# A second block that adds in place, with one list buffer per tile and a reordered list of operations

### Which function is being tuned?

```python
x = x + xattn(layernorm(x), ctx, ctx, mask, w_q, w_k, w_v, w_o)   # 16 heads of 16, rope
x = x + ffn(layernorm(x), ...)

def ffn(h):                    # h: S=4, B=512, H=256; attention runs over the 4 rows of S
    qkv = layernorm(h, ln1) @ qkv_weight.T              # 16 heads, 4 key/value heads
    attn = causal_softmax(q @ k.T / 4) @ v              # 4 x 4 scores per head and column
    hidden = h + attn @ proj_weight.T
    y = layernorm(hidden, ln2)
    top_probs, top_idx = top_k(softmax(y @ router_weight.T), 2)      # of 8 experts
    moe = sum over the two: top_prob * (gelu(y @ w1[e]) @ w2[e])     # 256 -> 512 -> 256
    return hidden + moe
```

### What does the change do?

The sum `h` of each tile is made in the rows of x that were loaded or computed (`xt`), after these have been stored to the output, so it needs no buffers of its own and `keep` waits for its tile's store instead of the addition of two tiles before. The stores of tiles 0 and 1 are issued earlier. `lists` has four buffers, and the waits for `scatter` of two tiles before are gone. The scheduler's urgency gets a term per kind (`favour`), a smaller weight of the tile's number and a smaller slack. The load of the exponential's table that follows a second-normalisation `root` stands behind the `n2`, `twin` or first `full2` that comes before the next operation that needs a table. `SEAM` is 4 and 8 in place of 12 and 16 for its last two entries.

```diff
-SEAM = {GROUPS: 4, GROUPS + 1: 7, GROUPS + 2: 12, GROUPS + 3: 16}
+SEAM = {GROUPS: 4, GROUPS + 1: 7, GROUPS + 2: 4, GROUPS + 3: 8}
...
+    favour = {"ao": 3, "gates": 20, "full2": -8, "T": -5, "moments": 12, "v0": -20, "ids": 5, "rank": -20, "exps": 3, "twin": -12, "rn": 12, "stats": -20, "firstd": 5, "shares": -20, "top": -8, "score": 8, "keep": 3, "T2": 3, "place": 5, "hadd": -12, "qkv": -3, "router": -8, "aout": 20, "mix": 5, "rates": -20, "again": 3, "proj": 5, "first": -8, "res": -8, "yout": 20, "root": -20}
...
-        add(("keep", j), ("rates", 0 if j > 0 else -1), ("res", j - 2), ("n2", j - 2), ("qkvout", j, B - 1))
+        add(("keep", j), ("rates", 0 if j > 0 else -1), ("qkvout", j, B - 1))
...
-        add(("n2", j), ("rn", j), ("scatter", j - 2))
+        add(("n2", j), ("rn", j))
...
-        add(("ids", j), ("rn", j), ("scatter", j - 2))
+        add(("ids", j), ("rn", j))
...
-        return to_end[i] - 6 * i[1]
+        return to_end[i] - 1 * i[1] + favour.get(i[0], 0)
...
-    began = listed(0.6)
+    began = listed(0.3)
...
-    hs = [sb(f"h{i}", [P, B, D]) for i in range(2)]
-    lists = [sb(f"lists{i}", [P, 2, B, WIDE]) for i in range(2)]
+    lists = [sb(f"lists{i}", [P, 2, B, WIDE]) for i in range(QT)]
+    hs = [xv[:, :, j, :] for j in range(QT)]
...
+    LOAD_BEHIND = [("n2", j) for j in range(QT)] + [("twin", j) for j in range(QT)] + [("full2", j, 0) for j in range(QT)]
...
         for i, (name, dst) in enumerate((("wqkv", qkvw), ("wproj", projw))):
             sp.dma_start(dst, io[name].rearrange("(k p) n -> p k n", p=P)).then_inc(small_in[i], 16)
+            sp.dma_start(sum_rows[i], xv[:, :, i, :]).then_inc(x_out[i], 16)
...
-        for j in range(QT):
-            sp.dma_start(sum_rows[j], xv[:, :, j, :]).then_inc(x_out, 16)
+        for j in range(2, QT):
+            sp.dma_start(sum_rows[j], xv[:, :, j, :]).then_inc(x_out[j], 16)
...
-                pool.dma_start(sum_rows[j], hs[j % 2][:, :, :], accum_op=ALU.add).then_inc(sum_out[j], 16)
+                pool.dma_start(sum_rows[j], hs[j][:, :, :], accum_op=ALU.add).then_inc(sum_out[j], 16)
...
+        load_after = {}
+        for item in tabled:
+            later = mine[mine.index(item) + 1:]
+            soon = later[:next((n for n, i in enumerate(later) if i in tabled), len(later))]
+            chain = [i for i in soon if item[0] == "root" and i in LOAD_BEHIND]
+            load_after[chain[-1] if chain else item] = item
...
-                if j > 1:
-                    act.wait_ge(*by_act("n2", j - 2))
-                    act.wait_ge(sum_out[j - 2], 16)
+                act.wait_ge(x_out[j], 16)
+                if j == 0:
+                    act.wait_ge(*by_dve("firstd", 0))
...
-                if j > 1:
-                    act.wait_ge(*by_pe("T2", j - 2, KC - 1))
-                    act.wait_ge(scattered[j - 2], 16 * 8)
```

More of the change, by code:

```diff
@@ L1170, in second_block @@
     first_in, const_in, router_in, small_in = sem("lncol_in"), sem("const_in2"), sem("router_in"), [sem("wqkv_in"), sem("wproj_in")]
-    expert_in, x_out = sem("expert_in"), sem("x_out")
+    expert_in, x_out = sem("expert_in"), [sem(f"x_out{j}") for j in range(QT)]
     sum_out = [sem(f"sum_out{j}") for j in range(QT)]
@@ L1227, in _ @@
         sp.dma_start(lncol[:, :, :], io["lncol"]).then_inc(first_in, 16)
+        sum_rows = out.rearrange("(s t p) d -> t p s d", s=B, p=P)
         for i, (name, dst) in enumerate((("wqkv", qkvw), ("wproj", projw))):
             sp.dma_start(dst, io[name].rearrange("(k p) n -> p k n", p=P)).then_inc(small_in[i], 16)
+            sp.dma_start(sum_rows[i], xv[:, :, i, :]).then_inc(x_out[i], 16)
         for tile, name in ((iota, "iota"), (base[0], "region"), (below.bitcast(mybir.dt.uint16), "below"), (every.bitcast(mybir.dt.uint16), "every"), (steps39, "steps39"), (lane, "lane"), (turns, "turns")):
@@ L1234, in _ @@
         sp.dma_start(router[:, :, :], io["router"].rearrange("(k p) n -> p k n", p=P)).then_inc(router_in, 16)
-        sum_rows = out.rearrange("(s t p) d -> t p s d", s=B, p=P)
-        for j in range(QT):
-            sp.dma_start(sum_rows[j], xv[:, :, j, :]).then_inc(x_out, 16)
+        for j in range(2, QT):
+            sp.dma_start(sum_rows[j], xv[:, :, j, :]).then_inc(x_out[j], 16)
         for e in range(E_ - 2):
@@ L1260, in _ @@
                 pool.wait_ge(*by_dve("hadd", j, 1))
-                pool.wait_ge(x_out, 16 * QT)
-                pool.dma_start(sum_rows[j], hs[j % 2][:, :, :], accum_op=ALU.add).then_inc(sum_out[j], 16)
+                pool.wait_ge(x_out[j], 16)
+                pool.dma_start(sum_rows[j], hs[j][:, :, :], accum_op=ALU.add).then_inc(sum_out[j], 16)
             elif item[0] == "scatter":
@@ L1269, in _ @@
                         pool.indirect_dma_start(list_dram, bass.IndirectOffsetOnAxis(rows_to[:, j, i, s:s + 1], 0),
-                                                lists[j % 2][:, i, s, :].bitcast(U32), None).then_inc(scattered[j], 16)
+                                                lists[j][:, i, s, :].bitcast(U32), None).then_inc(scattered[j], 16)
     @block.scalar
@@ L1280, in load_table_for_next @@
                     nc.scalar.activation(tiny[:, tabled.index(item):tabled.index(item) + 1], ident[:, 0:1], ACT.Sqrt if comes == "root" else ACT.Exp)
+        mine = [item for item in order if item[0] in ON_ACT]
+        load_after = {}
[4 more added lines that the diff above has]
+            load_after[chain[-1] if chain else item] = item
         for item in order:
@@ L1290, in _ @@
                     nc.scalar.activation(std[:, :], varc[:, :], ACT.Sqrt).then_inc(act_done, 1)
-                if r > 0:
-                    load_table_for_next(item)
             elif kind == "first":
@@ L1332, in _ @@
                 j = item[1]
-                if j > 1:
-                    act.wait_ge(*by_act("n2", j - 2))
-                    act.wait_ge(sum_out[j - 2], 16)
+                act.wait_ge(x_out[j], 16)
+                if j == 0:
+                    act.wait_ge(*by_dve("firstd", 0))
                 for s in range(B):
-                    last = nc.scalar.activation(hs[j % 2][:, s, :], xv[:, s, j, :], ACT.Identity, scale=rate1[:, j, s:s + 1], bias=shift1[:, j, s:s + 1])
+                    last = nc.scalar.activation(hs[j][:, s, :], xv[:, s, j, :], ACT.Identity, scale=rate1[:, j, s:s + 1], bias=shift1[:, j, s:s + 1])
                 last.then_inc(act_done, 1)
@@ L1341, in _ @@
                 act.wait_ge(*by_dve("rn", j))
-                if j > 1:
-                    act.wait_ge(*by_pe("T2", j - 2, KC - 1))
-                    act.wait_ge(scattered[j - 2], 16 * 8)
                 for s in range(B):
-                    last = nc.scalar.activation(lists[j % 2][:, 0, s, 0:D], hs[j % 2][:, s, :], ACT.Identity, scale=rstd[:, s:s + 1], bias=shift[:, s:s + 1])
+                    last = nc.scalar.activation(lists[j][:, 0, s, 0:D], hs[j][:, s, :], ACT.Identity, scale=rstd[:, s:s + 1], bias=shift[:, s:s + 1])
                 last.then_inc(act_done, 1)
@@ L1350, in _ @@
                 act.wait_ge(*by_act("n2", j))
-                nc.scalar.activation(lists[j % 2][:, 1, :, 0:D], lists[j % 2][:, 0, :, 0:D], ACT.Copy).then_inc(act_done, 1)
+                nc.scalar.activation(lists[j][:, 1, :, 0:D], lists[j][:, 0, :, 0:D], ACT.Copy).then_inc(act_done, 1)
             elif kind == "full2":
@@ L1360, in _ @@
                 nc.scalar.activation(logits[:, :, :], logits[:, :, :], ACT.Exp).then_inc(act_done, 1)
-                load_table_for_next(item)
+            if item in load_after:
+                load_table_for_next(load_after[item])
     @block.vector
@@ L1451, in _ @@
                 dve.wait_ge(*by_act("keep", j))
-                half = hs[j % 2][:, 2 * i:2 * i + 2, :].rearrange("p s d -> p (s d)")
-                last = nc.vector.tensor_tensor(half, proj_bank[:, :], half, ALU.add)
+                half = hs[j][:, 2 * i:2 * i + 2, :]
+                last = nc.vector.tensor_tensor(half, proj_bank[:, :].rearrange("p (s d) -> p s d", s=2), half, ALU.add)
             elif kind == "stats":
@@ L1457, in _ @@
                 for s in pair:
-                    step(nc.vector.bn_stats(stats[:, s, :], hs[j % 2][:, s, :]))
+                    step(nc.vector.bn_stats(stats[:, s, :], hs[j][:, s, :]))
                 settle()
@@ L1479, in _ @@
                     dve.wait_ge(const_in, 16 * 9)
-                if j > 1:
-                    dve.wait_ge(scattered[j - 2], 16 * 8)
-                last = nc.vector.tensor_copy(lists[j % 2][:, :, :, D].bitcast(U32), tokid[:, j, :, :])
+                last = nc.vector.tensor_copy(lists[j][:, :, :, D].bitcast(U32), tokid[:, j, :, :])
             elif kind == "gates":
@@ L1514, in _ @@
                 step(nc.vector.tensor_tensor(chosen[:, :, :, :], chosen[:, :, :, :], pos[:, :, :].unsqueeze(1).to_broadcast([P, 2, B, E_]), ALU.mult))
```

(4 more changed lines are left out.)

### What did one profiled run look like?

One profiled execution on the slowest core, in us unless ns is written; L12 is line 12 of the kernel. 1 busy time (PEld: TensorE's weight loads), 2 busy tenths in 40 slices (PEclk: granted clock), 3 DMA queues, 4 the chain that ended last, 5 costly groups with the idle time before them and its releaser, 6 DMA issues. The chain is left out here.

```text
span 826.0 us, 13232 instructions
## 1 busy us (share of the span) xinstructions
PE 703.4 (85%) x4300; PEld 428.1 (52%) x4300; DVE 555.9 (67%) x916; ACT 492.6 (60%) x952; POOL 356.5 (43%) x262
## 2 busy tenths in 40 slices
PE   3356889999899999899989999989756489999996
PEld 2242334443444434344334333667546488999996
DVE  4949777778777777788987873368554435555563
ACT  2010577778667776577775778577444316677763
POOL 4964606176025382054569960000234432544434
PEclk9675799999999999999999999999777789999999
DMA  9575273868557482207868850099223745633321
GB/s 259 204 226 156 78 250 125 241 191 271 160 177 219 125 277 98 80 2 211 254 230 278 272 215 1 3 307 392 91 65 77 257 106 134 137 34 40 37 32 20
DMA packets 59718, 130.71 MB, mean 158 GB/s; under 512 B 8868, under 2 KB 26308, under 8 KB 58196
## 3 DMA queue, kind: packets, MB, share of 16 engines
q1 hardware_dynamic: 33364, 72.86, 27.2%
q0 software_dynamic: 16848, 35.95, 16.9%
q10 hardware_dynamic: 9440, 21.06, 8.5%
HBM read 80.80 MB, written 69.39 MB: 182 GB/s over the span
## 5 line engine op out<-in xcount | busy, mean ns | idle before, releaser
L757 DVE TENSOR_REDUCE mx<-wide 128x2 f32<-128x1024 f32 x256 | 305.2, 1222 | 83.5 <-PE wide L928 82.5
L616 ACT ACTIVATE probs<-narrow 128x512 f32<-128x512 f32 x488 | 267.1, 601 | 88.1 <-PE narrow L966 86.2
L966 PE MATMUL narrow<-qst,kst 51*128 51x512 f32 x488 | 179.8, 457 | 3.5 <-ACT probs L616 3.4
L928 PE MATMUL wide<-kst,qst 49*128 49x512 f32 x512 | 157.6, 470 | 20.5 <-DMA kst<-k_pieces 8.9
L966 PEld LDWEIGHTS narrow<-qst,kst 51*128 51x128 f32 x488 | 77.6, 187 | 143.8 <-ACT probs L616 95.4
L981 PE MATMUL values<-probs,vaug 128*17 128x512 f32 x1024 | 137.0, 608 | 1.4 <-ACT probs L616 0.8
L1721 POOL DMA_INDIRECT out<-res,token x39 | 60.7, 1557 | 90.1 <-DMA out<-res,token 64.8
L928 PEld LDWEIGHTS wide<-kst,qst 49*128 49x128 f32 x512 | 67.0, 195 | 42.1 <-DVE mx L757 25.9
L462 POOL TENSOR_TENSOR turn_b<-turn_a,tab 128x1024 f32<-128x1024 f32 x10 | 24.2, 2423 | 111.6 <-ACT turn_a L610 111.0
L1269 POOL DMA_INDIRECT list_rows<-lists,rows_to x32 | 33.4, 1044 | 65.0 <-DVE rows_to L1521 56.5
L1746 ACT ACTIVATE h_hi<-narrow 128x512 fp32r<-128x512 f32 x39 | 23.3, 598 | 41.4 <-PE narrow L1826 41.4
(11 more groups left out here) (280 smaller groups left out, 1335.0 us busy)
## 6 DMA issues: line engine op xcount, KB each, us to landing
list_rows<-in_w ACTq DMA_DIRECT2D x56, 342.0 KB, 5.0
kst<-k_pieces SPq DMA_DIRECT2D x14, 784.0 KB
k_pieces<-turn_a SPq DMA_DIRECT2D x16, 512.0 KB, 5.2
w_hi<-w_hi SPq DMA_DIRECT2D x16, 512.0 KB, 12.1
w_lo<-w_lo SPq DMA_DIRECT2D x16, 512.0 KB, 12.9
turn_a<-in_w POOLq DMA_DIRECT2D x11, 512.0 KB, 6.3
w_hi<-turn_b POOLq DMA_DIRECT2D x11, 512.0 KB, 3.0
w_lo<-turn_a POOLq DMA_DIRECT2D x11, 512.0 KB, 4.7
```

The source lines that it names most:

```text
L616: nc.scalar.activation(probs[:, n % NP, :], score_bank(n), ACT.Exp, scale=DK ** -0.5).then_inc(exp_done, 1)
L757: last = nc.vector.tensor_reduce(mx[quad % 2][:, qt, :, hp, kh], slot[:, :, :], axis=AX.X, op=ALU.max)
L928: last = nc.tensor.matmul(slot[:, i, :], qst[u % 3][r:r + R_MAX, h, P * qt:P * qt + P], kst[u % 3][r:r + R_MAX, h, 512 * kh:512 * kh + 512 ...
L966: nc.tensor.matmul(score_bank(n), kst[u % 3][r:r + R_ALL, h, P * kt:P * kt + P], qst[u % 3][r:r + R_ALL, h, :], start=True, stop=True).the ...
```

### How fast was the old version?

| | |
|---|---|
| time, median of 3 runs | 832.9 us (832.36 to 833.14) |
| profiled execution, time and span | 827.76 us, 826.0 us |
| TensorE busy, share of the span | 703.4 us, 85% |
| VectorE, ScalarE, GpSimd busy | 555.9, 492.6, 356.5 us |
| 600 to 620 us: TensorE, VectorE, ScalarE busy | 10.20, 9.71, 9.81 of 20 us |
| 600 to 620 us: granted clock of TensorE | 0.70 of full speed |
| 680 to 700 us: TensorE busy | 19.21 of 20 us |

### What did the forecast say?

It saw no saturated engine between 535 and 671 us, only tile chains waiting on each other, ending through additions, router and scatters. Gains of 8.5 + 2 + 1.2 + 4, about 16 us, gave 817 us, range 806 to 827.

### Faster or slower?

Faster: a run takes 2.6% less time than it did.

The changed kernel took 810.1 us (median of 4 runs, 806.6 to 812.8) against 832.6 us of the kernel before, measured beside it (4 runs, 826.4 to 833.1). The ratio is 0.974, with a 95% interval of 0.970 to 0.978. In the traces the spans are 826.0 us before and 810.8 us after, 15.2 us apart, while the medians are 22.5 us apart: the traced execution after is the slowest of its four (812.8 us), and the one before (827.8 us) lies 5 us under its median. The first part of the kernel moves by itself: its last weighing (the last eight products of probabilities and values) begins between 519.23 and 529.61 us in the eleven traces of this study, though no kernel's instructions differ ahead of it. So stages are measured from the last weighing.

A forecast was written before the change was run, and what follows sets the result against it.

The forecast's parts named there:

- The direction: Whole kernel: faster by over 0.2% with chance 0.90, within 0.2% with 0.03, slower with 0.07.
- the waits: Second attention block: ScalarE's two waits for additions into the output go, as each tile's sum has its own place; 8.5 us.
- the table loads: Behind a root: the load moves after the normalisation, saving 0.9 us for each of the last two or three tiles; 2 us.
- the shorter warm stretch: Ahead of the last output projection: 8 warm instructions instead of 24, until the projection's operands become the limit; some 1.2 us.
- the new order: Second attention block: scheduling moves ready work ahead of or behind the chain; unknown from the rows, estimated at 4 us.
- No engine was the limit, and the lists came late: Between 535 and 671 us: tile chains wait on each other; GpSimd waited 56.5 us for the four scatters' row numbers.
- The way to the other side: Long ScalarE or VectorE pieces precede the router chain and TensorE's clock falls: 836 us; chance of slower 0.07.

### Why was the prediction right in its time and wrong in its split?

The time of 810.1 us lies inside the range of 806 to 827 us, 7 us under the 817 us given. The direction was right, and the largest term, the waits, was sized right. That the sum came no further off is partly luck: two terms that brought nothing measurable (3.2 us together, for the table loads and the shorter warm stretch) stood beside one, the new order, that was given a third of its size. The sum of 15.7 us met 22.5 us.

Stages are counted here from the last weighing, the last eight products of probabilities and values of the cross-attention; the way to the experts is the time from there to the experts' first turn of rows on TensorE.

**The main cause.** VectorE no longer stands idle for the router and the additions of the early tiles while the attention of the later ones waits behind them in its queue. Two things made room for that: buffers that let the work run ahead, and an order that puts tile 2's shares (the division of its attention weights by their sum) and most of tile 3's scores before tile 0's gates. With tile 0's router and tile 1's second addition alone put back ahead of tile 2's shares, the changed kernel took 819.3 us in place of 810.1 us: VectorE idled 9.87 us there, and the way to the experts grew by 7.6 us (138.2 to 145.8). This spot is needed for the gain and isn't all of it. With the terms per kind at zero tile 0's router is out of the way as well, and yet the kernel took 825.0 us: VectorE waited 12.45 us at another place, for ScalarE's exponential of tile 1, and tile 2's shares started after 70.3 us all the same. One trace each:

| kernel | tile 2's shares start | last addition starts | from it to the last row numbers | experts' first turn | median time |
|---|---|---|---|---|---|
| before | 71.1 us | 122.5 us | 16.8 us | 155.4 us | 832.6 us |
| old order, waits removed | 67.8 us | 114.7 us | 16.8 us | 147.5 us | 823.7 us |
| needs of tile j - 2 removed as well, old urgency | 71.2 us | 110.7 us | 16.8 us | 143.4 us | 819.6 us |
| the same, tile 3's additions ahead of tile 2's gates | 71.3 us | 114.7 us | 20.2 us | 151.1 us | 823.9 us |
| old buffers and waits, order terms alone | 74.3 us | 108.4 us | 17.4 us | 146.3 us | 819.2 us |
| changed, terms per kind at zero | 70.3 us | 119.0 us | 17.2 us | 152.0 us | 825.0 us |
| changed, tile 0's router ahead of tile 2's shares | 75.0 us | 111.2 us | 17.8 us | 145.8 us | 819.3 us |
| changed, tile 2's gates ahead of the last addition | 58.5 us | 104.5 us | 16.2 us | 137.2 us | 812.3 us |
| changed, with the old seam | 60.3 us | 100.9 us | 17.8 us | 135.6 us | 812.1 us |
| changed, with the old seam and table loads | 60.3 us | 100.5 us | 17.9 us | 135.4 us | 811.1 us |
| changed | 62.0 us | 103.3 us | 17.9 us | 138.2 us | 810.1 us |

The old seam is the longer warm stretch of TensorE at the end of the cross-attention. With the old seam and table loads kept, the way to the experts falls from 155.4 to 135.4 us in three steps: 7.9 us when the waits go (155.4 to 147.5), 4.1 us when the scheduler may use that (147.5 to 143.4), and 8.0 us from the terms, weight and slack of the order (143.4 to 135.4). The middle step isn't clear of the noise in the timed medians (823.7 and 819.6 us). Either side alone gives about half of the measured change: 11.4 us for the buffers with the freed needs (831.0 - 819.6) and 11.8 us for the order terms in the old buffers (831.0 - 819.2). In the old buffers tile 2's shares are late all the same (74.3 us), so the terms gain in another way there: VectorE's wait for router products falls from 33.1 to 9.3 us and ScalarE's for the additions into the output from 8.7 to 1.8 us, as GpSimd now issues tile 1's addition (590.90 us) ahead of tile 0's scatter (601.43 us), behind which it stood before. Which of the terms do this was not taken apart. Nor was TensorE's clock: from 40 to 100 us after the last weighing it was granted 0.80 of full speed before and 0.94 in the changed kernel, so some of the shorter way is faster products, and how much isn't known.

**No engine was the limit, and the lists came late.** Right. GpSimd waited 56.5 us for row numbers before and 7.2 us after, while its wait for the first additions of the projection grew from 79.4 to 111.6 us. What follows from it was not said: the last two scatters now stand back to back (they start 10.5 us apart, the last taking 9.9 us), so GpSimd is close to its limit at the end of the block. In the kernel with the order terms alone the last row numbers were ready at 649.89 us, but their scatter began at 653.40 us, behind the one before it.

**The waits for the additions, 8.5 us.** The prediction gave this to ScalarE's two waits, in tiles 2 and 3, for the addition of the tile two before into the output. Right. With the old order kept and only the waits gone, the way to the experts was 7.9 us shorter and the median 823.7 us against 831.0 us, by the ratio of 0.990 some 8 us of the time. The prediction took them from the sum of 8.7 us in the list of waits and not from the transfers of 12.94 and 6.12 us in the chain, and that was the better size.

**The new order, 4 us.** This is the step that failed in size. It was estimated as half of the waits, without a row behind it. The terms, weight and slack alone, in the kernel before, gave 11.8 us of median; on top of the removed waits the whole new order took 12.1 us off the way to the experts (147.5 to 135.4), 8.0 us of it by the terms, weight and slack. A warning was at hand in the trace of before: VectorE waited 33.1 us in four pieces for the router's products, one of them 6.46 us long with tile 2's shares behind it in its queue, and no term of the sum was taken from those waits. Their sum would not have sized the term either. It was 22.8 us with only the waits removed, 13.9 us with the needs gone too and 10.6 us in the changed kernel, and 9.3 us with the order alone in the old buffers, whose way to the experts is 8.1 us longer than that of the changed kernel.

**The table load behind the root, 2 us.** The prediction took 0.9 us off each of the last two or three tiles, as ScalarE's load of the exponential's table would no longer stand ahead of the second normalisation. This step failed: nothing of it came. Putting the loads back in the kernel with the old seam gave 811.1 against 812.1 us, and 135.4 against 135.6 us of the way to the experts. In the new order only tile 0's load moves. In tile 3 the root at 628.48 us is followed by the load at 628.70 us, since tile 2's router exponential has to run before tile 3's normalisation at 632.35 us. In tile 0 the normalisation begins 2.02 us behind its root instead of 2.44 us, and the load then delays the second half of `full2`, which ends 8.81 us behind the root instead of 7.86 us. The prediction read the cost of a load from the old order and didn't ask where it would go in the new one. The load's own 1.28 us agrees with the 1283 ns that the Trainium skill states (ScalarE: Activation LUTs, What ACT_TABLE_LOAD costs).

**The seam, 1.2 us.** The prediction expected this from the warm products of TensorE cut from 24 to 8 ahead of the last output projection. In place, and not seen in the time. The way from the last weighing to the second block's first normalisation fell from 12.56 to 10.75 us, 1.8 us, as the warm stretch ahead of the last projection shrank from 2.84 to 1.06 us. But with the old seam put back the kernel took 812.1 us (ratio to before 0.974 to 0.986), not distinguishable from the 810.1 us, and its trace shows the way to the experts 2.6 us shorter. TensorE's granted clock was 0.53 over 5 us of the changed kernel's trace where it was 1.00 with the old seam, and twelve products took 7.15 us there in place of 4.14 us. In a kernel with the short seam and the same order up to there, but tile 2's gates moved further on, they took 4.14 us, and tile 2's shares started after 58.5 us, against 62.0 us in the changed kernel and 60.3 us with the old seam. So the 1.8 us is kept when the clock holds and lost when it falls. Whether the short seam makes a fall likelier stays open: of the four kernels that have it, two ran at 0.76 and 0.82 of full speed from 12 to 40 us after the last weighing, and two at 0.94 and 1.00.

**The way to the other side, 836 us.** The prediction's strongest way to a slower kernel was a poor list order together with a lower clock of TensorE behind the shorter warm stretch. The order did matter about as much as was said there, but with the sign turned. With the terms at zero, so with another list order, the kernel took 825.0 us, so that a poor order gives back 15 of the 22 us and still not all. The sum there doesn't close by itself: 12 us on top of 817 us is 829 us, and 836 us needs 19. The lower clock was seen in the changed kernel's trace (0.53 over 5 us) without making it slower than before.

### What carries over to other kernels?

When short chains share in-order queues, look for long waits of an engine that have later tiles' ready work behind them: such a wait is what a new order can fill (9.87 us of it, put back, cost 9 us here), and it is a better place to look than a fraction of some other wait. The sum of such waits doesn't size the gain, as other waits take their place (9.3 us of them at 146.3 us to the experts, 10.6 us at 138.2 us). A freed buffer pays once by its wait and again by the order that it allows, and an order can avoid the same wait in the old buffers, so the two overlap. An edit that was costed in the old order (a load behind another instruction) has to be looked up in the new one, and a swap near the end of a chain may do little or turn into waits for another engine (4.82 and 3.93 us here, with the last tile's additions put ahead of the gates of the tile before).

### What did the runs show of the hardware?

The same code ahead of the last weighing took from 519.2 to 529.6 us in eleven traces. That is about one half of this change, so single spans can't rank such kernels, while a stretch that starts at an instruction near the change gave the steps above.

TensorE's granted clock was low at the end of the block: 0.65 of full speed from 622 to 656 us in the changed kernel, so part of that stretch was at the lower of its two levels of 1.2 and 2.4 GHz. Sixteen small products of the router took 3.58 us at 637.37 us and 1.95 us at 628.02 us in the same trace. The tail behind the last addition kept within 16.2 to 17.9 us in ten of the eleven kernels, and was 20.2 us in the one where tile 2's gates had slid into it.
